# Attention step on TensorE: the build moved behind the products, its eviction behind the exponential

### What does this kernel compute?

```python
q_c  = rms_norm(x @ wq_down.T);   q = concat(q_c @ wq_up.T, rope(q_c @ wq_rope.T))
kv_c = rms_norm(x @ wkv_down.T);  k_nope, v = split(kv_c @ wkv_up.T)      # 16 heads
k = concat(k_nope, rope(x @ wk_rope.T))
scores = where(causal, q @ k.T / sqrt(192), -inf)
out = softmax(scores) @ v
x = layernorm(x + out @ wo.T)
x = layernorm(x + ffn(x))
```

### What was edited?

In each step the build (or the turning of outputs) goes from its place between scores and transposes to the end of the step. On ScalarE the eviction of the build goes behind the exponential of the step, and behind the small exponential that ends a tile. Operations, shapes, buffers and semaphores are the same.

```diff
             for n in range(NGRP + 3):
                 if n < NGRP:
                     scores(n)
-                    side(n)
                 if 0 <= n - 2 < NGRP:
                     turn(n - 2)
                 if 0 <= n - 3:
                     values(n - 3)
+                side(n)
...
             for n in range(NGRP + 3):
-                if side_job(n):
-                    side_copy(side_job(n))
                 if n < NGRP:
                     h, t, g, G, width, tile = groups[n]
...
                     if ends_tile(n) and G > 1:
...
                         sca.activation(fac[:, tile_cols(n)], nmx[:, tile_cols(n)], AF.Exp,
                                        bias=top[:, tile % 16:tile % 16 + 1],
                                        scale=-1.0).then_inc(c_wgt, 1)
+                if side_job(n):
+                    side_copy(side_job(n))
                 if ends_tile(n - 3):
```

### What did one profiled run look like?

One profiled execution on the slowest core, in us unless ns is written; L12 is line 12 of the kernel. 1 busy time (PEld: TensorE's weight loads), 2 busy tenths in 40 slices (PEclk: granted clock), 3 DMA queues, 4 the chain that ended last, 5 costly groups with the idle time before them and its releaser, 6 DMA issues.

```text
span 2854.5 us, 49150 instructions; the slowest of 8 cores (2846.4 to 2854.5 us)
## 1 busy us (share of the span) xinstructions
PE 2747.2 (96%) x18296; PEld 1490.9 (52%) x18296; DVE 1348.6 (47%) x2557; ACT 801.9 (28%) x1570; POOL 110.5 (4%) x211
## 2 busy tenths in 40 slices
PE   6999989999999999899999999999999999999997
PEld 4754436667676766544444444444444444444442
DVE  4342428888888888835798321302112031211216
ACT  2434106676766667603200000000000000000002
POOL 1100000000000000000000000000000000000000
PEclk9999999999999999999999999999999999999999
DMA  9744353500001010063555444444444444444412
GB/s 155 127 82 79 78 107 51 93 17 12 19 11 20 11 20 7 1 173 79 107 126 108 75 74 74 77 80 80 74 74 74 78 80 79 74 74 74 77 27 118
DMA packets 50083, 203.24 MB, mean 71 GB/s; under 512 B 5888, under 2 KB 18176, under 8 KB 33408
## 3 DMA queue, kind: packets, MB, share of 16 engines
q0 software_dynamic: 34752, 161.53, 33.1%
q1 hardware_dynamic: 15104, 38.57, 4.1%
HBM read 346.90 MB, written 14.68 MB: 127 GB/s over the span
## 4 chain that ended last, share of the span: by engine, by line
PE 89%; DVE 5%; issue 3%; DMA 1%; ACT 1%; SPq 0%; DVEq 0%; POOL 0%; ACTq 0%; POOLq 0%
PE pg L1086 17%; PE pu L1086 17%; PE pd L1104 16%; PE pkvA L329 4%; PE pSC L749 4%; PE pTC L782 4%; PE pSC L751 4%; PE pBC L728 4%; PE pOC L795 4%; PE pBC L720 4%; PE pd L1068 4%; PE pkvA L382 3%; PE pkvA L422 3%; DVE Pt L878 1%; DMA W<-xz 1%
## 5 line engine op out<-in xcount | busy, mean ns | idle before, releaser
L1086 PE MATMUL pg<-x1T,W 128*128 128x512 bf16 x2304 | 520.8, 379 | 1.7 <-ACT x1T L1120 1.7
L1086 PE MATMUL pu<-x1T,W 128*128 128x512 bf16 x2304 | 520.8, 379 | 0.0
L1104 PE MATMUL pd<-W,OH 128*128 128x512 bf16 x2304 | 500.6, 379 | 5.3 <-DVE xs L1230 5.3
L1245 DVE TENSOR_TENSOR OH<-gs,pu 128x512 bf16<-128x512 bf16 x144 | 99.0, 687 | 738.0 <-PE pu L1086 729.9
L1137 ACT ACTIVATE gs<-pg 128x512 bf16<-128x512 f32 x144 | 86.0, 597 | 1261.5 <-PE pg L1086 1261.4
L868 DVE TENSOR_REDUCE nmx<-pSC 128x1 f32<-128x1024 f32 x320 | 356.4, 1114 | 86.0 <-PE pSC L751 65.2
L1104 PEld LDWEIGHTS pd<-W,OH 128*128 128x128 bf16 x2304 | 223.9, 98 | 280.5 <-issue 13.5
L1086 PEld LDWEIGHTS pg<-x1T,W 128*128 128x128 bf16 x2304 | 225.3, 98 | 273.2 <-issue 1.9
L1086 PEld LDWEIGHTS pu<-x1T,W 128*128 128x128 bf16 x2304 | 225.4, 98 | 271.6
L836 ACT ACTIVATE P<-pSC,nmx 128x1024 bf16<-128x1024 f32 x320 | 328.2, 1026 | 82.2 <-DVE nmx L868 81.1
L1227 DVE TENSOR_TENSOR xs<-xs,pd 128x512 f32<-128x512 f32 x256 | 175.4, 687 | 255.8 <-PE pd L1104 255.8
(11 more groups left out here) (172 smaller groups left out, 2077.1 us busy)
## 6 DMA issues: line engine op xcount, KB each, us to landing
W<-wgu POOLq DMA_DIRECT2D x72, 1024.0 KB, 8.5
W<-wdn POOLq DMA_DIRECT2D x36, 1024.0 KB, 8.4
W<-xz POOLq DMA_DIRECT2D x24, 512.0 KB, 9.7
W<-wo POOLq DMA_DIRECT2D x4, 2048.0 KB, 35.8
xs<-xr SPq DMA_DIRECT2D x8, 1024.0 KB, 15.0
stg<-rw SPq DMA_DIRECT2D x16, 512.0 KB, 5.3
out<-xs SPq DMA_DIRECT2D x8, 1024.0 KB, 3.9
W<-wqd POOLq DMA_DIRECT2D x12, 512.0 KB, 6.1
```

What stands on the lines that cost most here:

```text
L1086: mm = ten.matmul(bank[:], gu(gi)[:, o:o + 128], x1T[:, dc * TOK + tt * 512:dc * TOK + tt * 512 + 512], start=(dc == 0), stop=(dc == NDC - 1))
L1104: mm = ten.matmul(pd(n), OH[:, o:o + 128], wd(u)[:, ic * 512:ic * 512 + 512], start=(ic == 0), stop=(ic == 7))
```

### How fast was the old version?

| | before |
|---|---|
| timed runs, median | 2859.38 us |
| profiled execution, time | 2855.62 us |
| profiled execution, span of the slowest core | 2854.5 us |
| TensorE busy (share of the span) | 2747.2 us (96%) |
| VectorE busy | 1348.6 us (47%) |
| ScalarE busy | 801.9 us (28%) |
| TensorE clock granted, mean | 0.993 of full speed |

### What was expected?

TensorE was taken as the bound, already full in steps with builds. Late steps in fifteen heads cost 15 to 66 us, likeliest 33, less some 4 won at the seventeenth step: 2888 us, range 2853 to 2922.

### Did it help?

New time over old: 1.0159, so slower.

The changed kernel takes 2903.05 and 2904.29 us, against a median of 2858.41 us of the kernel before in the same measurement: a ratio of 1.0159, 95% interval 1.0134 to 1.0183, or some 45 us.

A forecast was written before the change was run, and what follows sets the result against it.

The forecast's parts named there:

- The mechanism named: Steps with builds: the eviction moves behind exponential and VectorE's maximum, so TensorE waits before the next build, about 1.1 us if late.
- The ceiling: Attention stage: TensorE is full in steps with builds, 41.48 of 42.00 us; only the head's end idles, 24 us.
- The step that failed: Steps with builds: TensorE waits about 1.1 us where VectorE's maximum is late, near zero where on time; likeliest 33 us.
- two to four late steps a head: Building part of each head: estimated steps with a late maximum, 0.5 to 1.1 us each, fifteen heads, 15 to 66 us.
- the prediction's own example: 14th step of a head: scores ended at 800.5, maximum ran 801.76 to 802.97, TensorE would wait about 1.1 us.
- The transposes that ask sooner: Late steps: transposes ask about 0.9 us sooner for the preceding VectorE copy, costing something; no size of its own.
- The seventeenth step: Exponential no longer behind eviction of turned outputs: up to 0.5 us a head, 7 us in all; some 4 us counted.

### Why was the prediction right, and where its sum was not?

**The outcome.** A slowdown to 2888 us (2853 to 2922) was forecast, and the changed kernel takes 2904 us, against 2859. The mechanism named is the main cause: with the eviction behind the exponential, TensorE waits for ScalarE ahead of the next build, because builds share one buffer. In the kernel before such waits are absent; in the changed one they are 3.2 us a head, 48 us over fifteen heads. With TensorE's new order kept and only the eviction put ahead of the exponential again they are gone, and the time falls to 2869.9 us. With only the eviction moved and TensorE's order as before they are 11.85 us a head and the time is 3036.6 us, of which about 16 us go to a lower granted clock behind the longest waits.

**The ceiling was right.** The prediction said that there was nothing to win in the steps with builds. TensorE had been full there before (40.23 of 40.28 us in one head), and with the waits put there the stretch grew to 44.06 us.

**The step that failed: which steps wait.** The prediction said that a step waits about 1.1 us where VectorE's maximum is late and comes out near zero where it is on time, and counted two to four late steps a head, 33 us in all. The near zero was right only for steps among full ones: from the end of the scores through maximum, exponential and eviction to the next build takes 3.53 us, and TensorE has 3.52 us of work in that time. Such a chain has no slack, and a half-width group of 512 keys takes 0.22 us out of the transposes, 0.22 out of the products, and about 0.4 out of the scores. So nine steps a head wait 0.16 to 0.87 us, seven of them with their maximum on time (it starts 0.27 us after its scores end, as in most steps that do not wait). With VectorE relieved of all but one output addition a tile, the waits ahead of builds only fell from 3.2 to 2.9 us a head. With transposes added to the half-width groups, just the waits that have them in their chain shrank, by the 0.2 us added, and a head took 52.33 us instead of 52.28. Late steps there were two, within the count: the 14th and the turning. In the 14th, the prediction's own example, the size was near: 1.1 us were forecast, and TensorE waits 0.9 us more than before (0.70 ahead of the transposes and 0.46 ahead of the build, against 0.24 and none). But with VectorE relieved the wait ahead of that build stays (0.42 us), and of the 0.87 us ahead of the turning 0.28 go. So lateness is worth 0.3 us a head ahead of builds and about 0.5 ahead of transposes, some 12 us, where 33 were forecast; the other 2.9 us a head ahead of builds, 43 us, had no term. The added transposes show the cause, too little work of TensorE in the chain, for three of the nine waits; for the other six it is a count of that work, which comes within 0.12 us of each wait when VectorE is relieved. That the time still came out within 16 us of the forecast is in part luck: one term was too large and another was missing.

**The transposes that ask sooner.** The prediction named them and gave them no term of their own. TensorE's new order alone, with the eviction first, costs 12 us (2869.9 us, a ratio of 1.0043, interval 1.0025 to 1.0061): transposes that used to have the build ahead of them come right behind the scores and wait for VectorE's copy, 1.23 us a head instead of 0.34. Here VectorE's lateness is the cause: with one output addition a tile, the changed kernel's waits ahead of transposes fall from 0.85 us a head to 0.04.

**The seventeenth step.** Up to 0.5 us a head, 4 us in the sum, was to be won where the exponential no longer stands behind the eviction of the turned outputs. The end of a head did become 0.8 us shorter, 12 us in all, but not for that reason: the change made in that step alone left the head at 49.33 us, against 49.30, and only moved waits from the 18th step to the 17th. Of the 2.1 us that TensorE waited in a head's last three steps before, 1.9 were ahead of transposes, and the waits there that the profile names are for VectorE's copy. In the changed kernel TensorE waits 0.87 us ahead of the turning, and the wait for VectorE's copy that used to come next (0.59 us) is gone; that the one replaces the other is how I read it, and no run isolates it.

**The sum.** Per head: 3.2 us ahead of builds, 0.5 more ahead of transposes, 0.8 less in the last three steps make 2.9, and 2.98 was measured; fifteen heads are 44.7 us. The forecast had 33 us less 4.

The Trainium skill (Perfetto Trace Analysis, the section Matmuls) advises that independent groups of matmuls rotate through different PSUM banks, so that the eviction of one overlaps the matmuls of the next. The waits for evictions of the single build buffer agree, with 3.2 us a head; the kernel before shows that one buffer costs nothing when it is emptied early enough. A second build buffer was not tried.

### What carries over to other kernels?

Where two engines pass one buffer to and fro, add up the chain from the write that starts it to the next write, and compare it with the work that the waiting engine has in between, step by step: with equal sums every narrower step waits, though the mean utilisation looks comfortable (ScalarE was busy between six and seven tenths here). An eviction that frees a single buffer belongs ahead of work that waits for a third engine, unless the writer has a whole chain's time to spare. Price such a reorder by the narrowest steps, and not only by the latest ones.

### What did the runs show of the hardware that was not expected?

From the end of an eviction to the start of the matmul that waited for it there were about 0.25 us: the eviction from 864.23 took 0.59 us and the build started at 865.07. The median over the heads is 0.25 us in eight of the nine waiting steps. Between maximum and exponential, and between exponential and eviction, there was at most 0.1 us (863.03 to 863.12; 864.23 to 864.23). In a chain of 3.53 us that leaves no slack, the first is as large as a typical wait found here.

In the kernel with only the eviction moved, TensorE stood idle for about 2.4 us ahead of the build of 774.96, and from 775 to 778 us the granted clock was 0.50 (1.2 GHz): a build's sixteen matmuls took 1.86 us there instead of 1.06. In the kernel before and in the changed one the granted clock is 1.00 between 560 and 1160 us; in this one it is 0.98.
